# Emitting the flush of a recurrence's finished rows in pieces between the steps, in place of all at once at a chunk boundary

**Profile.** One profiled execution on the slowest core, in us unless ns is written; L12 is line 12 of the kernel. 1 busy time (PEld: TensorE's weight loads), 2 busy tenths in 40 slices (PEclk: granted clock), 3 DMA queues, 4 the chain that ended last, 5 costly groups with the idle time before them and its releaser, 6 DMA issues. The chain is left out here.

```text
span 8357.6 us, 320061 instructions; the slowest of 8 cores (8345.5 to 8357.6 us)
## 1 busy us (share of the span) xinstructions
PE 5738.4 (69%) x140178; PEld 4578.8 (55%) x140178; DVE 4011.2 (48%) x15310; ACT 1079.8 (13%) x1321; POOL 254.9 (3%) x438
## 2 busy tenths in 40 slices
PE   2644667667676766767676676777667577777777
PEld 2002667667666766667676666767667333333332
DVE  1435656666666666666666666644344211101111
ACT  0002000111111111111111111100000122222222
POOL 0010000000000000000000000000000000000000
PEclk9865555555555555555555555555555688889988
DMA  2210310000000000000000000000000133333322
GB/s 76 76 45 25 100 59 15 29 19 15 27 15 17 19 27 17 15 27 15 17 19 27 15 16 27 12 6 4 6 6 4 40 101 102 103 106 106 106 96 91
DMA packets 114025, 344.19 MB, mean 41 GB/s; under 512 B 42301, under 2 KB 51133, under 8 KB 103386
## 3 DMA queue, kind: packets, MB, share of 16 engines
q0 software_dynamic: 53632, 243.62, 8.7%
q1 hardware_dynamic: 50682, 71.69, 2.7%
q10 hardware_dynamic: 8320, 8.39, 0.3%
HBM read 281.73 MB, written 41.94 MB: 39 GB/s over the span
## 5 line engine op out<-in xcount | busy, mean ns | idle before, releaser
L975 PE MATMUL ps_sc<-y_fm,wrT 128*128 128x2 bf16 x114632 | 3729.6, 165 | 3.0 <-issue 2.2
L968 PE MATMUL ps_sc<-y_fm,wrT 128*128 128x2 bf16 x16376 | 2706.3, 165 | 1485.9 <-DVE y_fm L1005 1477.1
L975 PEld LDWEIGHTS ps_sc<-y_fm,wrT 128*128 128x128 bf16 x114632 | 3607.5, 104 | 11.9 <-issue 3.1
L968 PEld LDWEIGHTS ps_sc<-y_fm,wrT 128*128 128x128 bf16 x16376 | 1707.6, 104 | 1598.8 <-issue 1590.4
L995 DVE TENSOR_TENSOR scan_tmp<-ps_sc,u_st 128x8 f32<-128x8 f32 x2047 | 341.4, 167 | 855.7 <-PE ps_sc L975 703.1
L1002 DVE TENSOR_TENSOR scan_tmp<-ps_sc,u_st 128x8 f32<-128x8 f32 x2047 | 341.9, 167 | 561.5 <-PE ps_sc L975 553.7
L817 DVE TENSOR_TENSOR qr<-qr,qt 128x1024 f32<-128x1024 f32 x384 | 468.1, 1219 | 1.3 <-issue 1.3
L1011 DVE TENSOR_TENSOR scan_tmp<-y_fm,dec_bc 128x16 f32<-128x16 bf16 x2046 | 358.5, 175 | 197.5 <-issue 12.6
L1013 DVE TENSOR_TENSOR scan_tmp<-scan_tmp,v_st 128x16 f32<-128x16 f32 x2046 | 359.6, 176 | 161.9 <-issue 12.2
L1005 DVE TENSOR_TENSOR y_fm<-scan_tmp 128x8 bf16<-128x8 f32 x2047 | 342.9, 168 | 162.8 <-issue 13.5
L998 DVE TENSOR_TENSOR y_fm<-scan_tmp 128x8 bf16<-128x8 f32 x2047 | 342.8, 167 | 158.5 <-issue 8.8
(11 more groups left out here) (206 smaller groups left out, 4231.4 us busy)
## 6 DMA issues: line engine op xcount, KB each, us to landing
wqf_sb<-wqfc_h POOLq DMA_DIRECT2D x128, 512.0 KB, 3.8
wqp_sb<-wqpr_h POOLq DMA_DIRECT2D x64, 1024.0 KB, 5.3
x_sb<-x SPq DMA_DIRECT2D x64, 512.0 KB
qload<-W_fc POOLq DMA_DIRECT2D x64, 512.0 KB, 3.6
qload<-W_proj POOLq DMA_DIRECT2D x64, 512.0 KB, 4.1
wmodf<-wmod POOLq DMA_DIRECT2D x8, 3072.0 KB, 11.8
out<-x_sb SPq DMA_DIRECT2D x32, 512.0 KB, 2.8
ynT_h<-ystage SPq DMA_DIRECT2D x32, 256.0 KB, 2.6
```

The costliest lines, as they stand in the source:

```text
L968: fn0 = lambda e, e_=e_, hb=hb, prev0=prev0: e.matmul(ps_sc[:, hb + (e_ % 4) * 2:hb + (e_ % 4) * 2 + 2], wrT[:, 0 * D + e_ * 128:0 * D + ( ...
L975: fn = lambda e, e_=e_, k=k, hb=hb, prev0=prev0: e.matmul(ps_sc[:, hb + (e_ % 4) * 2:hb + (e_ % 4) * 2 + 2], wrT[:, k * D + e_ * 128:k * D ...
```

**Timings so far.**

| what | value |
|---|---|
| time, median of 2 runs | 8385.02 us (8362.63 to 8407.41) |
| profiled execution, its own time | 8359.15 us |
| span of its slowest core | 8357.6 us (cores 8345.5 to 8357.6 us) |
| TensorE matmul busy, whole span | 5738.4 us (69%) |
| VectorE / ScalarE busy, whole span | 4011.2 us (48%) / 1079.8 us (13%) |
| flush: matmul busy of its transposes (L896, L934) | 33.7 + 32.3 us, in 32 halves |
| flush: VectorE busy (L907, L910, L913, L915, L917, L924, L925, L940) | 93.3 us, in 32 halves |
| flush: ScalarE busy (L902, L908, L921, L929) | 133.2 us, in 32 halves |
| granted TensorE clock in the recurrence | 0.50 of full speed |

**Reference program.**

```python
z = sigmoid(einsum('bld,ed->ble', x, Wg) + bg)      # all steps
def step(h, inp):                                   # 2048 steps, one after the other
    x_t, z_t = inp
    error = x_t - (h @ Wr.T + br)                   # D = 1024
    h_new = decay_factor * h + one_minus * (z_t * error)
    return (h_new, h_new)
_, ys = scan(step, h0, (x_t_first, z_t_first))
y = moveaxis(ys, 0, 1)
mean = y.mean(-1); var = square(y - mean).mean(-1)
y = (y - mean) * rsqrt(var + EPS) * ln_w + ln_b
return einsum('bld,ed->ble', y, Wo) + bo
```

**Modification.** The body of `emit_flush` is cut into ten functions per sequence, twenty per flush. At a chunk boundary the program no longer emits the flush: it puts the twenty pieces in a queue, and after each step, ahead of the piece of the quantization, it emits one piece. The instructions, their operands and their number are the same, apart from one added drain on ScalarE ahead of each squared sum: in `i_st1` of the gate computation and in the flush's `f_st1`. Each half of the flush now waits for its own bank of `ps_bf` alone. After the last step the rest of the queue is emitted at once, as before.

```diff
             def i_st1(em, slot=slot, src_ap=src_ap):
...
                 em.wait("sc", "s_ld", p1m[('xl', slot)])
+                em.drain("sc")
                 p1m['sq'] = em.op("sc", lambda e: e.activation(
...
-    def emit_flush(B):
+    flushq = []
+    flpos = [0]
+
+    def queue_flush(B):
         buf = B % 2
...
+        def mk(b0):
+            def f_tr1(em, b0=b0, bank=bank):
+                em.wait("te", "s_dv", base_dv + 2 * (B + 1) * 128)
+                em.wait("te", "s_fl", flush_ev.get(B - 1, 0))
+                em.wait("te", pbf_free[bank][0], pbf_free[bank][1])
+                for c in range(KC):
+                    st = buf * 2048 + c * 2 + b0
+                    em.op("te", lambda e, bank=bank, c=c, st=st: e.transpose(
+                        ps_bf[:, bank * 1024 + c * 128:bank * 1024 + (c + 1) * 128],
+                        y_fm[:, st:st + 16 * 127 + 1:16], id_b[:]))
+                fm['tr1'] = em.inc_last("te", "s_tr")
+            def f_ev1(em, b0=b0, bank=bank):      # ACT: y_tm <- ps_bf
...
+            def f_st1(em, ytm=ytm):
+                em.wait("ve", "s_ev", fm['mev'])
+                em.op("ve", lambda e, ytm=ytm: e.reduce_sum(stat[:, 8:9], ytm, axis=AX.X))
+                em.drain("sc")
+                fm['msq'] = em.op("sc", lambda e, ytm=ytm: e.activation(
+                    sq_dump[:], ytm, AF.Square, bias=Z, accum_out=stat[:, 9:10]),
+                    inc="s_sc")
+                em.op("ve", lambda e: e.tensor_scalar(stat[:, 10:11], stat[:, 8:9],
+                                                      1.0 / D, None, op0=ALU.mult),
+                      drain=False)
+            def f_st2(em):                        # DVE: variance, waits for the square sum
...
+            def f_sd(em):                         # ACT: square root
...
+            def f_rc(em):                         # DVE: reciprocal and bias
...
+            def f_no(em, b0=b0, ytm=ytm):         # ACT: normalize y_tm
...
+            def f_tr2(em, b0=b0, bank=bank):      # PE: eight transposes back
...
+            def f_ev2(em, b0=b0, bank=bank):      # DVE: ystage <- ps_bf
...
+            def f_dma(em, b0=b0):                 # SP: store to ynT_h
...
+            return [f_tr1, f_ev1, f_st1, f_st2, f_sd, f_rc, f_no, f_tr2, f_ev2,
+                    f_dma]
+        for b0 in range(NB):
+            flushq.extend(mk(b0))
+
+    def drain_flush(n):
+        while n > 0 and flpos[0] < len(flushq):
+            flushq[flpos[0]](em)
+            flpos[0] += 1
+            n -= 1
...
     for t in range(1, L):
...
         if po == 0:
-            emit_flush(B - 1)
+            queue_flush(B - 1)
...
+        drain_flush(1)
         if t >= 2:
             drain_quant(1)
         if t % 2 == 1:
             drain_p1(t, 1)
-    emit_flush(NCH - 1)
+    queue_flush(NCH - 1)
+    drain_flush(10 ** 9)
     drain_quant(10 ** 9)
```

More of the change, by code:

```diff
@@ L884, in build_program @@
     ydma_mark = {}
-    def emit_flush(B):
+    flushq = []
+    flpos = [0]
+    def queue_flush(B):
         buf = B % 2
[L888 to L891, removed]
-        for b0 in range(NB):
[L893 to L951, removed]
@@ new lines, in queue_flush @@
+        fm = {}
+        def mk(b0):
+            bank = b0
+            ytm = y_tm[:, b0 * 1024:(b0 + 1) * 1024]
+            def f_tr1(em, b0=b0, bank=bank):
[9 more added lines that the diff above has]
+            def f_ev1(em, b0=b0, bank=bank):
+                em.wait("sc", "s_tr", fm['tr1'])
+                em.wait("sc", "s_ydma", ydma_mark.get(B - 1, 0))
+                fm['mev'] = em.op("sc", lambda e, b0=b0, bank=bank: e.copy(
+                    y_tm[:, b0 * 1024:(b0 + 1) * 1024],
+                    ps_bf[:, bank * 1024:(bank + 1) * 1024]), inc="s_ev", drain=True)
+            def f_st1(em, ytm=ytm):
[9 more added lines that the diff above has]
+            def f_st2(em):
+                em.wait("ve", "s_sc", fm['msq'])
+                em.op("ve", lambda e: e.tensor_scalar(stat[:, 12:13], stat[:, 9:10],
+                                                      1.0 / D, EPS, op0=ALU.mult,
+                                                      op1=ALU.add))
+                em.op("ve", lambda e: e.tensor_tensor(stat[:, 13:14], stat[:, 10:11],
+                                                      stat[:, 10:11], op=ALU.mult))
+                fm['mdv'] = em.op("ve", lambda e: e.tensor_tensor(
+                    stat[:, 12:13], stat[:, 12:13], stat[:, 13:14], op=ALU.subtract),
+                    inc="s_fl", drain=True)
+            def f_sd(em):
+                em.wait("sc", "s_fl", fm['mdv'])
+                fm['msd'] = em.op("sc", lambda e: e.activation(
+                    stat[:, 13:14], stat[:, 12:13], AF.Sqrt, bias=Z), inc="s_sc")
+            def f_rc(em):
+                em.wait("ve", "s_sc", fm['msd'])
+                em.op("ve", lambda e: e.reciprocal(stat[:, 11:12], stat[:, 13:14]))
+                fm['mnm'] = em.op("ve", lambda e: e.tensor_scalar(
+                    stat[:, 14:15], stat[:, 10:11], stat[:, 11:12], -1.0,
+                    op0=ALU.mult, op1=ALU.mult), inc="s_fl")
+            def f_no(em, b0=b0, ytm=ytm):
+                em.wait("sc", "s_fl", fm['mnm'])
+                fm['mno'] = em.op("sc", lambda e, b0=b0, ytm=ytm: e.activation(
+                    y_tm[:, b0 * 1024:(b0 + 1) * 1024], ytm, AF.Identity,
+                    scale=stat[:, 11:12], bias=stat[:, 14:15]), inc="s_sc",
+                    drain=False)
+            def f_tr2(em, b0=b0, bank=bank):
+                em.wait("te", "s_sc", fm['mno'])
+                for k in range(KC):
+                    em.op("te", lambda e, bank=bank, b0=b0, k=k: e.transpose(
+                        ps_bf[:, bank * 1024 + k * 128:bank * 1024 + (k + 1) * 128],
+                        y_tm[:, b0 * 1024 + k * 128:b0 * 1024 + (k + 1) * 128],
+                        id_b[:]))
+                fm['tr2'] = em.inc_last("te", "s_tr")
+            def f_ev2(em, b0=b0, bank=bank):
+                em.wait("ve", "s_tr", fm['tr2'])
+                em.wait("ve", "s_ydma", em.cnt["s_ydma"])
+                mev = em.op("ve", lambda e, bank=bank: e.tensor_copy(
+                    ystage[:], ps_bf[:, bank * 1024:(bank + 1) * 1024]),
+                    inc="s_fl", drain=False)
+                pbf_free[bank] = ("s_fl", mev)
+                fm['mev2'] = mev
+                if b0 == NB - 1:
+                    flush_ev[B] = mev
+            def f_dma(em, b0=b0):
+                em.wait("sy", "s_fl", fm['mev2'])
+                em.dma_fence("sy", "s_ydma")
+                dstv = ynT_h.ap()[b0, :, :, B * 128:(B + 1) * 128].rearrange(
+                    "k p i -> p k i")
+                srcv = ystage[:].rearrange("p (k i) -> p k i", k=KC)
+                em.op("sy", lambda e, dstv=dstv, srcv=srcv: e.dma_start(dstv, srcv),
+                      inc="s_ydma", k=16)
+                if b0 == NB - 1:
+                    ydma_mark[B] = em.cnt["s_ydma"]
+            return [f_tr1, f_ev1, f_st1, f_st2, f_sd, f_rc, f_no, f_tr2, f_ev2,
+                    f_dma]
```

**Estimate beforehand.** The prediction took the kernel to be bound by the recurrence, TensorE matmuls and VectorE waiting for each other, to about 6.5 ms. A 250 us stall removed less 90 us paid back gave 160 us off about 8365: 8205 us, range 8160 to 8265.

**Outcome.** New time over old: 0.9765, so faster.

The kernel after takes 8191.5 us (median of 11 runs) against 8433.41 us for the kernel before (median of 10 runs). The ratio is 0.9765, with a 95% interval from 0.9732 to 0.9797; it leaves out runs in which cores of the chip ran at a lower clock, so it is not the ratio of the two medians. The profiled execution spans 8183.1 us where it was 8357.6 us, 174.5 us less.

A forecast was written before the change was run, and what follows sets the result against it.

The forecast's parts named there:

- the stall: At 15 chunk boundaries, a whole flush between two steps holds the scan up about 16.7 us each, 250 us for 15.
- TensorE's program as the place of the stall: At 15 chunk boundaries a whole flush was said to stand in TensorE's program between two steps, costing about 16.7 us each.
- What is paid back: In the steps following chunk boundaries, the spread flush work lengthens steps: 75 us plus 15 us, 90 us in all.
- each of twelve flushes: Flushes up to about step 1,600, where quantization pieces use up the free time: 5.5 us paid for each.
- 2.4 us for VectorE: Per flush half in the 12 flushes beside weight quantization: estimated 2.4 us paid for VectorE's work.
- 0.4 us for the transposes: Per flush half, two groups of eight transposes, 1.05 us each, mostly hidden in TensorE's wait: 0.4 us paid.
- each of the last three: The last three of the 15 spread flushes: about 2.8 us paid for each.
- 15 us for VectorE waiting behind ScalarE: In the spread flushes, VectorE waits behind ScalarE's other work: 15 us added to the 75 us paid.
- 0.7 us per step as free: In each recurrence step some 0.7 us of added VectorE work costs nothing and the rest is paid.
- a time within 2% of before: Whole kernel: a time within 2% of the kernel before was given a chance of 0.52.
- a larger gain: Whole kernel: faster by over 2% was given a chance of 0.45.
- The way to a slower kernel: Queueing behind ScalarE lengthens all 20 steps by 1 us: 20 us per flush, about 8415 us; slower had chance 0.03.

**Why the prediction was right.**

**The main cause.** The kernel became faster because the instructions of the recurrence no longer stand, in the program order of TensorE and of VectorE, behind a whole chain of work that hops between TensorE, ScalarE and VectorE. Before, each of 15 chunk boundaries held the scan up for 15.87 us more than after, 238.1 us in all; with all twenty pieces emitted at one place, but otherwise the new code, the stall came back and the kernel took 8348.49 us, a ratio to before of 0.9974 against 0.9765 for the change. In that run the state for the next step was written at 6196.04 us and its matmuls began at 6210.53 us, because two groups of transposes ahead of them each waited 5.71 us for a normalization on ScalarE. That the rewritten flush itself is cheaper, with its waits for one bank, is ruled out beyond the 13.4 us by which the recurrence of that run is shorter than before; there the first transposes have 0.9 us of idle time ahead of them in all, for the last state of a step, where before had 16.2 us.

The prediction named TensorE's program as the place of the stall. That is only part of it: VectorE's program held the step as long. With all pieces at one place the step's first multiply on VectorE began at 6211.68 us, 0.08 us after the flush's last copy on that engine, and in the kernel before it followed that copy within 0.1 us at all 15 boundaries. Since that copy waits for the same transposes, the stall would by these rows have stood even if TensorE's matmuls alone had been set free. What either order costs without the other no run shows.

No matmul passed one that waited: between 6196.44 and 6202.12 us TensorE did nothing in that run, although matmuls behind the wait had all that they needed. The Trainium skill, "TensorE: Matmul & The Clock Gate", section "Architectural detail: the array is 16× 32×32, not 1× 128×128", says that TensorE's queue may take weight loads ahead of running matmuls, and describes no other reordering; the trace agrees, with a weight load of the recurrence at 6210.43 us under transposes that ran from 6209.73 to 6210.74 us, and none during the wait.

**The stall.** The prediction took 16.7 us for each boundary from a single one and 250 us for fifteen; measured were 238.1 us, 15.87 us each. The boundary that it read is one of the longest (19.20 us between multiplies, where the mean of the fifteen is 18.61 us), and a step without a flush at these places takes 2.74 us in the mean, not 2.52 us.

**What is paid back.** The prediction gave 90 us: 5.5 us for each of twelve flushes (its own terms, 2.4 us for VectorE and 0.4 us for the transposes in each of two halves, add up to 5.6 us), 2.8 us for each of the last three, whose chunks hold no quantization, and 15 us for VectorE waiting behind ScalarE. Measured were 60.1 us: 4.8 us for each of the twelve (57.3 us in the 24 steps behind the boundaries) and 1.3 us for each of the last three, less 1.2 us elsewhere in the recurrence. That VectorE pays it was right, and so was its price in the twelve: the steps with VectorE's pieces became 2.7 us longer per half and the steps behind them 0.4 us shorter. With VectorE's other pieces held back by a step wherever the flush has one, the kernel took 8148.43 us and paid 17.8 us.

Three sizes were off, each on the dear side. The largest is the 15 us of waiting behind ScalarE: VectorE's idle time ahead of the flush's row sums and reciprocals is 4.0 and 1.0 us in all, and that lies in the sixteenth flush, which is still emitted at once. Second, the transposes were put at 0.4 us per half; over both groups of a half the steps changed by -0.18 us in the first half and by 0.36 us in the second. Third, and this bears on the last three flushes most, the prediction took 0.7 us per step as free, from the start of one multiply to the next. VectorE waits twice in a step, 0.73 us ahead of the first multiply and 0.45 us ahead of the second, and a late first multiply uses up the second wait. So a lone piece of 1.22 us made its step 0.60 us longer and the next 0.51 us shorter.

The stall was sized 12 us too high and the repayment 30 us too high, and the two errors offset one another in part: 250 - 90 = 160 us were forecast, 238.1 - 60.1 = 178.0 us measured, and 8205 us against 8191.5 us. That the forecast came so close is in part luck. The prediction also gave a time within 2% of before a chance of 0.52 and a larger gain 0.45; the measured ratio of 0.9765 is the larger gain.

**What kind of distance is needed.** The way to a slower kernel that the prediction named was that queueing behind ScalarE lengthens each of the twenty steps of a flush by 1 us. It did not occur: the 24 steps behind a boundary became together 4.1 us longer in the mean, not 20 us. How much of the gain hangs on which distance was measured by emitting several pieces together. With each half in three steps (first the transposes, then the six pieces of ScalarE and VectorE, then the transposes back and the rest) the kernel took 8245.74 us. An empty step ahead of the transposes back took 97 us of TensorE's waiting away but only 26.8 us of time; the step with VectorE's block of 3.0 us stayed 3.36 us longer than before in the first half and 2.79 us in the second. The last 32.4 us came when that block, of which 0.49 us or more is its own wait for the square root, was cut into pieces that go to separate steps.

By this ladder 13.4 us of the 178.0 us come with emitting the flush behind the next step's matmuls, 132.2 us with spreading each half until no transposes wait, and 32.4 us with spreading VectorE's pieces. The 132.2 us are not TensorE's waits alone. From all pieces at one place to the kernel with the empty step, TensorE's idle time ahead of the transposes back fell from 193.5 to 11.4 us, but VectorE's idle time fell as well, from 37.1 to 4.2 us ahead of the row sum and from 85.6 to 5.3 us ahead of the copy; how the 132.2 us divide between the two stays open.

**What to carry to other kernels.**

Where a loop's critical path runs over two engines that execute in program order, a side chain that hops between engines can cost the loop nearly its whole latency if it is emitted at one place (15.87 us here), however little each engine works on it; emit one link per iteration, so that each operation finds its input ready when its turn comes. Then look for the engine on which the pieces still meet other filler work in the same iteration, and stagger the two: here that was worth another 39.3 us of span. Price a piece over its step and the next together, since a step can hold more than one wait that absorbs it.

**What the runs showed that was not expected.**

Spreading the flush gave ScalarE more table loads, since its square roots now fall between sigmoids of the gate computation: 13 ahead of the flush's square root where there were 7, and 22 ahead of the sigmoid where there were 16, at 1.283 us each, 15.4 us more. No cost of it shows: VectorE waited 1.0 us in all for the square roots. The Trainium skill, "ScalarE: Activation LUTs", section "What ACT_TABLE_LOAD costs", gives about 1283 ns for the load, which the trace has to the nanosecond, and about 1380 ns more for a drain with every switch; in the kernel after, a load ahead of the flush's square root began at 2912.53 us, within 0.02 us of the end of ScalarE's operation before it, and the square root followed at 2913.83 us, 0.01 us after the load, so no such drain shows there.

Eight transposes of 1.05 us, put behind a step's matmuls, lengthened their steps by no more than 0.04 us in the mean at three of their four places in a flush (0.32 us at the fourth), although TensorE's wait for the next state is only about 0.7 us in a free step.
